# Runs of two indirect transfers between pauses, in place of four, in a mixture-of-experts kernel

## The chip, the cores and the metric

The program runs on one core of a Trainium2 chip. The metric is the device time of one execution in microseconds (us): 1565.19 us is the median of three executions (1562.95, 1565.19 and 1579.53). A lower time is better.

## The reference

The input is 4096 tokens of 128 features (4 sequences of 1024), in float32. Six layers follow one another, each on a layer norm of its input and each added to it:

```
x = x + 0.5 * gelu_mixture(norm(x))      # 8 experts, two per token
x = x + state_space(norm(x))
x = x + 0.5 * gelu_mixture(norm(x))      # the same weights again
x = x + 0.5 * swiglu_mixture(norm(x))    # 8 experts, two per token
x = x + receptance(norm(x))
x = x + 0.5 * swiglu_mixture(norm(x))    # the same weights again
```

A gelu mixture takes, for each token, the two largest of eight gate logits, a softmax over these two, and the two experts' outputs `gelu(x @ w1 + b1) @ w2 + b2` (hidden width 512), weighted and summed, and then a layer norm with gain and bias. A swiglu mixture does the same with `(silu(x @ w1) * (x @ w3)) @ w2` (hidden width 256), without that last norm.

## The kernel before

The kernel is written engine by engine. TensorE (PE), VectorE (DVE), ScalarE (ACT), GpSimd (POOL) and SyncE (SP) each have a list of instructions in a fixed order, and they meet at semaphores.

**A mixture.** The function `mixture` runs three times: a gelu mixture first, then, after the state-space layer, the joint program (the second gelu mixture and the first swiglu mixture in one loop), and after the receptance layer a last swiglu mixture. The 4096 tokens are 32 groups of 128, cut into four parts for each mixture; the first gelu mixture has parts of 4, 12, 12 and 4 groups, the joint one parts 0 to 3 of 4, 12, 8 and 8 (gelu) and parts 4 to 7 of 8, 8, 8 and 8 (swiglu), and the last 8, 12, 8 and 4. For each part VectorE works out where each of a token's two copies goes in a table of slots in HBM that is ordered by expert (`index`, line L920). POOL then **sends** the part: for each group and each of the two choices, one indirect DMA writes 128 rows of 512 bytes into `slots_x` (L1190). PE works through the table in iterations of four tiles of 128 slots: it turns them (L602, `turn_set`), multiplies by the first weights (L611) and, after ACT's gelu or silu (L708, L712), by the second (L622); VectorE adds the bias (L960), and ACT stores the result to `slots_y` (L718). There are 23 iterations in the first and last mixtures and 46 in the joint one. When a part's tiles are through, POOL **fetches** them: for each group and choice one indirect DMA gathers 128 rows of `slots_y` (L1199). VectorE weights and sums the two choices (`combine`, L996) and, for gelu, finds the norm's variance (L1018), and POOL takes its power of minus a half (L1206).

**What SP does.** In each iteration SP issues four fills of an expert's weights (L507) and one load of the four tiles after next (L499, `xs` from `slots_x`). Before the first load of a part it waits until all sends of that part have landed (L522).

**The order on POOL.** POOL has no loop: its list is written out by hand, from the `power(0)` behind the definitions to the last `fetch`. In the joint program the piece that this text speaks of most is: `final_power(0, 0)` (a wait for VectorE), the fetches of part 1, `power(4)` among them (the scale of the tokens of part 4, which VectorE, PE and VectorE again turn into its `index`), `send(4)`, `power(5)`, `fetch(2, 0)` and `fetch(2, 1)`, `final_power(2, 0)` and `send(5)`. `gate_power` (L1162) is what POOL does behind a send.

**Runs and pauses.** POOL's indirect transfers are not sent in one row: after each `RUN` of them the function `rest` puts one short operation of POOL and waits for its end. In `send` this is tested on the transfer's number `n` (not in part 0, and not ahead of the first), in `fetch` on the group's number `g`. `rest` is a power of 128x4 elements into a tile `pause` that nobody reads (L1177), or, where `shifting` is set and one is still due, one of eight additions of the post-norm bias to `x` (`shift`, L1169), which have to be done anyway in each gelu mixture.

Of the kernel before, what the change touches and what calls it, by code (L numbers as in the profile page):

```python
# [39 lines left out]
MOST = max(max(groups) for groups in ALL_PARTS)  # L40
BODY = 4
UNROLL = 2
RUN = 4


def tiles_of(groups):
# [262 lines left out]
def mixture(nc, name, kinds, x, res, ident, slots_x, slots_y, spare, begun=None, prefetch=(), block_diag=None, out=None, start=None):  # L309
# [38 lines left out]
    with ExitStack() as ctx:  # L348
# [806 lines left out]
        def _(pool):  # L1155
# [16 lines left out]
            def rest(shifting=False):  # L1172

                if gelu and shifting and shifts.n < GROUPS // SUB:
                    shift()
                    return
                rests.step(pool.tensor_tensor(pause[:, :], res["ones"][:, 0:SUB], res["neg_half"][:, 0:SUB], ALU.pow))  # L1177
                rests.settle()

            def send(p, groups=None):  # L1180
# [4 lines left out]
                for g in groups or range(PART_GROUPS[p]):  # L1185
                    for k in range(TOP):
                        n = g * TOP + k
                        if p and n and n % RUN == 0:
                            rest(shifting=p == PARTS - 1)
# [3 lines left out]
            def fetch(p, q, beside_products=True, choices=range(TOP)):  # L1193

                for k in choices:
                    for g in range(q * SUB, (q + 1) * SUB):
                        if beside_products and g % RUN == 0:
                            rest(shifting=p == 1)
# [741 lines left out]
```

## Time and profile before

| | |
|---|---|
| median of three executions | 1565.19 us |
| the profiled execution | 1561.31 us |
| its span | 1559.5 us |
| mean granted TensorE clock in it | 0.867 |
| PE busy | 1090.2 us, 70% |
| POOL busy | 820.8 us, 53% |
| DVE, ACT busy | 764.0 and 551.7 us, 49% and 35% |

The profiled execution is 3.9 us under the median. The span is the time from the first instruction to the last. "Busy" counts an engine's own instructions, not the time its sequencer spends on waits, registers or on issuing transfers. "PE" is the matmuls, "PEld" the loading of their weights, and "SPq", "ACTq" stand for the sequencers of SP and ACT. In a row of a timeline, the bracket gives how long the engine was idle before the instruction and what released it.

### The profile page before, as it was taken

To read this page: it belongs to the slowest core of one execution; us is meant where nothing else is said; L and a number is where in the kernel's file an instruction comes from. 1 tells how busy PE (TensorE), PEld (TensorE's weight loads), DVE (VectorE), ACT (ScalarE), POOL (GpSimd) and SP (SyncE) were. 2 spreads that over 40 slices of the span, in tenths; PEclk is the share of its full clock that TensorE was granted. 3 is DMA by queue.
4 is the path that set the end of the run, shared out by engine and by line. 5 is a ranking of instruction groups with operands and counts; after the bars stand their busy time and mean duration, and the time that the engine had idled before them with its cause. 6 is when DMAs were issued, how large, how long until landed. Compare 5 with 4: busy or idle time off the path is not lost. (4 is left out here: it accounts for less than half of the span.)

```text
span 1559.5 us, 28079 instructions
## 1 busy us (share of the span) xinstructions
PE 1090.2 (70%) x6835; PEld 906.1 (58%) x6836; DVE 764.0 (49%) x2839; ACT 551.7 (35%) x1653; POOL 820.8 (53%) x800
## 2 busy tenths in 40 slices
PE   3678879637566889887675666099889845858772
PEld 2668878533256789776575565044344334758672
DVE  5332325167772233546362522369969965434332
ACT  1334546356323455553131212143244121213231
POOL 3666372631056754576735683455735717673633
PEclk9898999868867999999797977589999966989895
DMA  8746567300023555555544554000000003546663
GB/s 247 240 150 192 195 207 247 113 18 0 0 103 125 168 187 190 180 189 176 170 173 141 175 164 139 27 1 0 1 0 0 0 3 123 198 160 220 197 203 100
DMA packets 198795, 199.74 MB, mean 128 GB/s; under 512 B 22213, under 2 KB 140311, under 8 KB 198679
## 3 DMA queue, kind: packets, MB, share of 16 engines
q1 hardware_dynamic: 123138, 136.22, 25.6%
q0 software_dynamic: 16384, 33.59, 7.1%
q10 hardware_dynamic: 59156, 28.57, 6.4%
q8 instruction: 50, 0.82, 0.2%
q14 instruction: 67, 0.54, 0.1%
HBM read 52.44 MB, written 49.02 MB: 65 GB/s over the span
## 5 line engine op out<-in xcount | busy, mean ns | idle before, releaser
L611 PE MATMUL gelu_hb<-gelu_xsT,gelu_weights 128*128 128x128 f32 x2208 | 325.0, 294 | 21.7 <-issue 19.2
L611 PEld LDWEIGHTS gelu_hb<-gelu_xsT,gelu_weights 128*128 128x128 f32 x2208 | 297.3, 209 | 26.7 <-issue 22.8
L708 ACT ACTIVATE gelu_hid<-gelu_hb,gelu_weights 128x128 f32<-128x128 f32 x736 | 208.7, 376 | 196.2 <-remote 87.1
L622 PE MATMUL gelu_ob<-w,gelu_hid 128*128 x1472 | 212.8, 288 | 25.2 <-issue 15.2
L1190 POOL DMA_INDIRECT slots_x<-gelu_xn,gelu_index x160 | 157.3, 983 | 119.0 <-DVE gelu_index L920 73.5
L622 PEld LDWEIGHTS gelu_ob<-w,gelu_hid 128*128 128x128 f32 x1472 | 193.2, 203 | 30.1 <-issue 29.9
L960 DVE TENSOR_TENSOR gelu_ys<-gelu_ob,bias 128x128 f32<-128x128 f32 x184 | 52.1, 291 | 318.3 <-PE gelu_ob L622 204.4
L602 PE MATMUL gelu_turn<-ident,gelu_xs 128*128 128x128 f32 x276 | 61.5, 308 | 94.1 <-DMA gelu_xs<-slots_x 62.2
L611 PE MATMUL swiglu_hb<-swiglu_xsT,swiglu_weights 128*128 128x128 f32 x736 | 110.7, 300 | 6.6 <-ACT swiglu_xsT L701 6.6
L1199 POOL DMA_INDIRECT gelu_xn<-slots_y,gelu_index x88 | 85.9, 976 | 50.5 <-DMA slots_y<-gelu_ys 24.2
L1851 POOL TENSOR_TENSOR rwkv_tw<-rwkv_tw,rwkv_qr 128x512 f32<-128x512 f32 x64 | 79.4, 1272 | 52.9 <-DVE rwkv_tw L1810 43.9
L611 PEld LDWEIGHTS swiglu_hb<-swiglu_xsT,swiglu_weights 128*128 128x128 f32 x736 | 101.9, 215 | 7.8 <-ACT swiglu_xsT L701 7.3
L951 DVE TENSOR_TENSOR gelu_hid<-gelu_sil,gelu_hb 128x256 f32<-128x256 f32 x92 | 38.2, 418 | 134.6 <-ACT gelu_sil L712 68.5
L701 ACT COPY gelu_xsT<-gelu_turn 128x256 f32<-128x256 f32 x138 | 52.2, 378 | 142.5 <-PE gelu_turn L602 83.7
L951 DVE TENSOR_TENSOR swiglu_hid<-swiglu_sil,swiglu_hb 128x256 f32<-128x256 f32 x92 | 38.5, 419 | 123.6 <-ACT swiglu_sil L712 58.2
L602 PEld LDWEIGHTS gelu_turn<-ident,gelu_xs 128*128 128x128 f32 x276 | 35.8, 156 | 104.8 <-DMA gelu_xs<-slots_x 65.2
L1190 POOL DMA_INDIRECT slots_x<-swiglu_xn,swiglu_index x64 | 62.9, 983 | 53.7 <-DVE swiglu_index L920 35.5
L622 PE MATMUL gelu_ob<-s,gelu_hid 128*128 x368 | 65.9, 308 | 29.8 <-DVE gelu_hid L951 23.1
L712 ACT ACTIVATE gelu_sil<-gelu_hb 128x256 f32<-128x256 f32 x92 | 34.2, 382 | 130.1 <-PE gelu_hb L611 77.9
L712 ACT ACTIVATE swiglu_sil<-swiglu_hb 128x256 f32<-128x256 f32 x92 | 34.8, 383 | 120.7 <-PE swiglu_hb L611 62.5
L1810 DVE TENSOR_TENSOR_SCAN rwkv_tw<-rwkv_qd,rwkv_carry,rwkv_bank_a 128x512 f32<-128x512 f32 x64 | 76.6, 1260 | 0.0
L622 PEld LDWEIGHTS gelu_ob<-s,gelu_hid 128*128 128x128 f32 x368 | 55.6, 216 | 34.6 <-issue 34.4
(372 smaller groups left out, 2050.3 us busy)
## 6 DMA issues: line engine op xcount, KB each, us to landing
gelu_weights<-w SPq DMA_DIRECT2D x184, 258.0 KB
gelu_weights<-s SPq DMA_DIRECT2D x92, 256.0 KB
swiglu_weights<-s SPq DMA_DIRECT2D x92, 256.0 KB
gelu_xs<-slots_x SPq DMA_DIRECT2D x69, 256.0 KB
slots_y<-gelu_ys ACTq DMA_DIRECT2D x138, 128.0 KB
swiglu_xs<-slots_x SPq DMA_DIRECT2D x23, 256.0 KB
slots_y<-swiglu_ys ACTq DMA_DIRECT2D x46, 128.0 KB
slots_x<-zeros SPq DMA_DIRECT2D x2, 1984.0 KB
```

The costliest lines, as they stand in the source:

```text
L602: last = pe.transpose(turn[:, j * P:(j + 1) * P], xs[:, odd * BODY + half * SET + j, :], ident[:, :])
L611: last = pe.matmul(hb[j][:, c * P:(c + 1) * P], weights[:, j, c * P:(c + 1) * P], xsT[j // SET][:, j % SET, :], start=True, stop=True)
L622: last = pe.matmul(o, hid[:, r, c * P:(c + 1) * P], w2[:, bass.ds(e, 1), c, :].rearrange("p a d -> p (a d)"), start=c == 0, stop=c == CH[k ...
L701: act.copy(xsT[half][:, :, :], turn[:, 0:SET * P].rearrange("p (j d) -> p j d", j=SET)).then_inc(set_ready, 1)
L708: last = act.activation(hid[:, j % RING, c * P:(c + 1) * P], hb[j][:, c * P:(c + 1) * P], ACT.Gelu, bias=weights[:, j, FF + c:FF + c + 1])
L712: act.activation(sil[:, j, :], hb[j][:, 0:FI], ACT.Silu).then_inc(sil_ready, 1)
L951: dve.tensor_tensor(hid[:, j % RING, 0:FI], sil[:, j, :], hb[j][:, FI:2 * FI], ALU.mult).then_inc(hid_ready, 1)
L960: dve.tensor_tensor(y, o, res["bias"][:, bass.ds(es[n] * D, D)], ALU.add).then_inc(y_done, 1)
L1190: pool.indirect_dma_start(slots_x[:, :], bass.IndirectOffsetOnAxis(index[p][:, k, g:g + 1], 0), tokens[p][:, g, :], None).then_inc(sent[p] ...
L1199: pool.indirect_dma_start(back[p][k][:, g, :], None, slots_y[0:(SLOT0[p] + PART_TILES[p]) * P, :], bass.IndirectOffsetOnAxis(index[p][:, k ...
L1810: dve.tensor_tensor_scan(tw[b][:, j % 2, 1:TILE + 1], q["d"][b][:, :], bank_a[b][:, :], carry[b][:, j:j + 1], ALU.mult, ALU.add).then_inc( ...
L1851: pool.tensor_tensor(T(b, 2), tw[b][:, j % 2, 0:TILE], q["r"][b][:, :], ALU.mult).then_inc(S["m_done"], 1)
```

## The change

One number changes: the run's length.

```diff
--- before.py
+++ after.py
@@ -40,7 +40,7 @@
 MOST = max(max(groups) for groups in ALL_PARTS)
 BODY = 4
 UNROLL = 2
-RUN = 4
+RUN = 2
 
 
 def tiles_of(groups):
```

`RUN` is read in two lines, the tests in `send` and in `fetch`. The instructions of PE, DVE, ACT and SP stay the same and in the same order. On POOL a pause now follows every second indirect transfer. The pauses of L1177 go from 79 to 185: 26 more in the first gelu mixture, 56 in the joint program and 24 in the last. The 16 additions of L1169 stay, but come earlier, since more places for them come up.

The first place is in the joint program, where the fetches of part 1 end and `power(4)` stands (L1158, 128x8); `raw_s1` and `raw_s3` are the targets of the two choices. Before:

```order
L1199 DMA raw_s1<-slots_y,gelu1_index1 128x128 x4
L1206 TENSOR_TENSOR gelu1_rstd21<-gelu1_ve21,neg_half 128x4
L1169 TENSOR_TENSOR x<-x,post_b 128x512
L1199 DMA raw_s3<-slots_y,gelu1_index1 128x128 x4
L1158 TENSOR_TENSOR gelu1_rstd<-gelu1_ve,neg_half 128x8
L1177 TENSOR_TENSOR gelu1_pause<-ones,neg_half 128x4
L1199 DMA raw_s1<-slots_y,gelu1_index1 128x128 x4
```

And now:

```order
L1177 TENSOR_TENSOR gelu1_pause<-ones,neg_half 128x4
L1199 DMA raw_s1<-slots_y,gelu1_index1 128x128 x2
L1177 TENSOR_TENSOR gelu1_pause<-ones,neg_half 128x4
L1199 DMA raw_s1<-slots_y,gelu1_index1 128x128 x2
L1206 TENSOR_TENSOR gelu1_rstd21<-gelu1_ve21,neg_half 128x4
L1177 TENSOR_TENSOR gelu1_pause<-ones,neg_half 128x4
L1199 DMA raw_s3<-slots_y,gelu1_index1 128x128 x2
L1177 TENSOR_TENSOR gelu1_pause<-ones,neg_half 128x4
L1199 DMA raw_s3<-slots_y,gelu1_index1 128x128 x2
L1158 TENSOR_TENSOR gelu1_rstd<-gelu1_ve,neg_half 128x8
L1177 TENSOR_TENSOR gelu1_pause<-ones,neg_half 128x4
```

Each row of four transfers has become two of two with a pause ahead of each; the addition L1169 that stood here has been done earlier, and pauses stand in its place.

The second place is the send of part 5 in the joint program, around `final_power(2, 1)` (L1206); `slots_x<-raw_s2` is a send. Before:

```order
L1190 DMA slots_x<-raw_s2,gelu1_index5 11776x128 x4
L1177 TENSOR_TENSOR gelu1_pause<-ones,neg_half 128x4
L1190 DMA slots_x<-raw_s2,gelu1_index5 11776x128 x4
L1206 TENSOR_TENSOR gelu1_rstd22<-gelu1_ve22,neg_half 128x4
L1177 TENSOR_TENSOR gelu1_pause<-ones,neg_half 128x4
```

And now:

```order
L1190 DMA slots_x<-raw_s2,gelu1_index5 11776x128 x2
L1177 TENSOR_TENSOR gelu1_pause<-ones,neg_half 128x4
L1190 DMA slots_x<-raw_s2,gelu1_index5 11776x128 x2
L1177 TENSOR_TENSOR gelu1_pause<-ones,neg_half 128x4
L1190 DMA slots_x<-raw_s2,gelu1_index5 11776x128 x2
L1177 TENSOR_TENSOR gelu1_pause<-ones,neg_half 128x4
L1190 DMA slots_x<-raw_s2,gelu1_index5 11776x128 x2
L1206 TENSOR_TENSOR gelu1_rstd22<-gelu1_ve22,neg_half 128x4
L1177 TENSOR_TENSOR gelu1_pause<-ones,neg_half 128x4
```

One pause has become three on the way to L1206, and the send of eight groups as a whole holds seven pauses in place of three.

## Rows read from the trace of the kernel before

**Rows 1.** The page: span; busy us, share and instructions of each engine; one DMA queue.

```profile
span 1559.5 us, 28079 instructions
...
PE 1090.2 (70%) x6835; PEld 906.1 (58%) x6836; DVE 764.0 (49%) x2839; ACT 551.7 (35%) x1653; POOL 820.8 (53%) x800
...
q0 software_dynamic: 16384, 33.59, 7.1%
```

**Rows 2.** Stretches: bounds and length; busy (instructions) of PE, PEld, DVE, ACT, POOL; clock; DMA.

```profile
97.12:280.79 183.67, 154.74 (x1243) 148.81 (x1241) 58.35 (x263) 96.19 (x339) 100.32 (x106) 0.95 0.64 203
506.00:600.05 94.05, 80.86 (x643) 78.06 (x642) 27.37 (x139) 47.61 (x169) 51.81 (x51) 0.93 0.54 180
1354.96:1504.54 149.58, 112.56 (x849) 106.33 (x849) 64.18 (x234) 40.98 (x117) 80.38 (x81) 0.92 0.60 197
179.25:194.94 15.69, 15.43 (x139) 15.20 (x138) 4.57 (x19) 11.02 (x40) 1.29 (x2) 1.00 0.60 199
1411.71:1425.76 14.05, 13.38 (x117) 13.00 (x117) 7.34 (x40) 4.56 (x12) 0.00 (x0) 1.00 0.71 243
```

**Rows 3.** The first three stretches, line L602 (PE, PEld) alone: four transposes an iteration.

```profile
97.12:280.79 183.67, 15.24 (x73) 8.98 (x73) 0.95 0.64 203
506.00:600.05 94.05, 7.91 (x37) 4.72 (x38) 0.93 0.54 180
1354.96:1504.54 149.58, 13.89 (x65) 7.18 (x65) 0.92 0.60 197
```

**Rows 4.** POOL in a run: start, length, operation, idle before and its releaser.

```profile
101.00 0.96 POOL L1190 DMA_INDIRECT slots_x<-gelu_xn,gelu_index  x1 [0.30 <-issue]
101.98 1.04 POOL L1177 TENSOR_TENSOR gelu_pause<-ones,neg_half 128x4 f32<-128x4 f32 x1
103.31 1.03 POOL L1190 DMA_INDIRECT slots_x<-gelu_xn,gelu_index  x1 [0.29 <-issue]
```

**Rows 5.** All engines around one send: a fill, the run's first transfer, ScalarE after it.

```profile
156.53 9.26 SPq L507 DMA_DIRECT2D gelu_weights<-w  x4
...
157.37 1.00 POOL L1190 DMA_INDIRECT slots_x<-gelu_xn,gelu_index  x1 [10.05 <-DVE gelu_index L920]
...
163.47 0.37 ACT L708 ACTIVATE gelu_hid<-gelu_hb,gelu_weights 128x128 f32<-128x128 f32 x1 [4.14 <-remote]
```

**Rows 6.** Chain of waits, 1450.8 to 1463: start, length, step, before and in a run.

```profile
1450.87 0.04 SPq L521
...
1451.12 0.70 SPq L499
```

**Rows 7.** PE at the first tile of a part: its wait for the load.

```profile
87.41 0.44 PE L602 MATMUL gelu_turn<-ident,gelu_xs 128*128 128x128 f32 x2 [4.65 <-DMA gelu_xs<-slots_x]
...
495.33 0.69 PE L602 MATMUL gelu_turn<-ident,gelu_xs 128*128 128x128 f32 x2 [10.49 <-DMA gelu_xs<-slots_x]
...
754.93 0.69 PE L602 MATMUL gelu_turn<-ident,gelu_xs 128*128 128x128 f32 x2 [4.44 <-DMA gelu_xs<-slots_x]
...
834.44 0.69 PE L602 MATMUL gelu_turn<-ident,gelu_xs 128*128 128x128 f32 x2 [14.73 <-DMA gelu_xs<-slots_x]
...
895.05 0.69 PE L602 MATMUL gelu_turn<-ident,gelu_xs 128*128 128x128 f32 x2 [3.53 <-DMA gelu_xs<-slots_x]
...
1354.96 0.44 PE L602 MATMUL swiglu_turn<-ident,swiglu_xs 128*128 128x128 f32 x2 [0.22 <-DMA swiglu_xs<-slots_x]
```

**Rows 8.** POOL between sends and fetches: waits, and the instruction behind a part's last send.

```profile
83.12 1.04 POOL L1162 TENSOR_TENSOR gelu_e<-e_temp,gelu_diff 128x4 f32<-128x4 f32 x1
...
604.71 1.02 POOL L1206 TENSOR_TENSOR gelu_rstd<-gelu_ve,neg_half 128x4 f32<-128x4 f32 x1 [19.40 <-DVE gelu_ve L1018]
...
664.06 1.00 POOL L1190 DMA_INDIRECT slots_x<-raw_s,gelu_index  x1 [10.53 <-DVE gelu_index L920]
...
724.75 1.06 POOL L1206 TENSOR_TENSOR gelu_rstd<-gelu_ve,neg_half 128x4 f32<-128x4 f32 x1 [8.33 <-DVE gelu_ve L1018]
...
1342.99 1.67 POOL L1162 TENSOR_TENSOR swiglu_e<-e_one,swiglu_diff 128x8 f32<-128x8 f32 x1
```

## The prediction

> **What bounds the kernel now.** Read the page first. No engine is full: PE is busy for 70% of the span and POOL for 53% [rows 1]. So the time is made of stretches, and I went on to the table by stretches [rows 2]. Where POOL does almost nothing, PE is all but full at a granted clock of 1.00: two iterations of the first gelu mixture take 15.69 us, 7.84 each, and two of the last swiglu mixture 14.05, 7.03 each. Where POOL sends and fetches, the same iterations take longer. The transposes, four to an iteration, count the iterations [rows 3]: 18, 9 and 16 in stretches of 183.67, 94.05 and 149.58 us, after the one with which the next iteration begins is taken off. At the quiet rate they would take 141.1, 70.6 and 112.5 us (the gelu rate for the second, which is gelu too). So 42.6, 23.5 and 37.1 us are lost beside POOL's transfers.
>
> The transfers there follow from the code. In the first stretch they are part 2's send (24), part 3's (8), the fetches of parts 0 and 1 (8 and 24) and 7 of part 2's, together 71; in the second 16 and 16 sent and 8 fetched, 40; in the third 16 and 8 sent, 16 and 24 fetched, 64. That is 0.60, 0.59 and 0.58 us lost for each transfer: the same in three places, so I take it as a price, 0.59.
>
> Why they cost anything is seen when the other engines are looked at beside a run [rows 5]. A run of four starts at 157.37; ACT, which had just worked, sits idle for 4.14 us until 163.47, and SP needs 9.26 us for four fills. The chain of waits shows the same from within a run [rows 6]: one step of SP's takes 0.04 us at 1450.87, ahead of the run that begins there, and 0.70 at 1451.12, in it. So while POOL's transfers go out back to back, the other sequencers crawl, and in a pause they run. This is the time that the change works on.
>
> **The change, part by part.** First the period. Inside a run a transfer takes 0.96 us and 0.30 go by ahead of it; a pause takes 1.04 and the next transfer comes 0.29 after it [rows 4]. So transfers start 2.31 us apart over a pause and 1.27 without one, and **each added pause costs POOL 1.04 us**. Runs of four repeat every 3 x 1.27 + 2.31 = 6.1 us, runs of two every 3.6.
>
> *Where PE waits for POOL, that is on the path.* PE's waits at the first tile of a part show it [rows 7]. Part 1 of the first mixture (4.65 us) and of the joint program (10.49) have 24 transfers and now 11 pauses for 5: 6 x 1.04 = 6.2 us each. Parts 6 and 7 (14.73 and 3.53) have 16 transfers and 7 pauses for 3: 4.2 each. Part 5 (4.44) stands behind a longer piece of POOL's list, from 604.71 on. There the fetches of part 1 ahead of `power(4)` get eight pauses in place of four additions, which I price like pauses (4 x 1.04 = 4.2); the last two fetches' 2.1 lie in the wait of 10.53 for part 4's index; `send(4)` gets four more, 4.2, ahead of `power(5)`, with which part 5's routing on VectorE begins; `fetch(2)`'s four lie in the wait of 8.33 before 724.75; `send(5)` adds 4.2 [rows 8]. Sum for part 5: 3 x 4.2 = 12.6. All together: 6.2 + 6.2 + 12.6 + 4.2 + 4.2 = **33.4 us of cost**. Three added pieces I cost at nothing. Behind the wait of 19.40 at 604.71, all that is added before it is hidden. Part 1 of the last mixture ends its send at 1342.99 and PE begins at 1354.96, 12.0 us later, where the first mixture needs 87.41 - 83.12 = 4.3; 6.2 more leaves 1.5 to spare. The fetches at a mixture's end, four added pauses each at most, have POOL waits beside them; without that cover it is 4.2 for each of three.
>
> *Where PE doesn't wait for POOL, the runs are relieved.* This holds for the 71, 40 and 64 transfers above, and for the 32 that are fetched in runs behind 895.05 (parts 4, 5 and half of 6), which I price the same: 207 x 0.59 = 122 us can be won at most. What comes back of it, the trace before doesn't show, as it has no runs of two. From below: if the loss goes with the time for which a run holds the others, little is won. If the crawl lasts from about 1.3 us after a run's first start (157.37 to the start of ACT's idle time at 159.33 is 2.0, so 1.3 to 2.0) to the return at 163.47, it is 4.1 to 4.8 us of 6.1; a run of two has 2 x 1.27 = 2.5 less, 1.6 to 2.3 of 3.6. For each transfer that is 4.8 / 4 = 1.20 and now 2.3 / 2 = 1.15 by the larger numbers, 1.03 and 0.80 by the smaller: 4 to 22% less. I take a tenth, 12 us, as the lower end. From above: a run of four costs 4 x 0.59 = 2.4 us though it holds for 4.1 to 4.8, so about two are bridged by work already handed out. If every pause refilled that, a run of two would cost nothing and all 122 came back. I take 45%, a little under the middle: the pauses are no longer than before, and a step at 0.70 us within a run says that some of the lost work goes on there already. 0.45 x 122 = **54.9 us of gain**.
>
> In sentences by themselves, what the Trainium skill says: "DMA: Bandwidth & Descriptors", section "Queues, rings and completion order", has each DMA engine take turns between the rows of queues packet by packet, and "Issuing engines are not separate DMA queues" has transfers of all engines interleave on the same 16 engines. By that the length of a run would not matter to anyone, the gain would be nothing and the cost would stay. The steps that slow down here are SP's own, not its transfers, which speaks against it as the whole story.
>
> **Sum**: 1561.3 + 33.4 - 54.9 = 1539.8 for the profiled execution. The median stands 3.9 above that execution, so I say **1544**.
>
> **The rivals.**
>
> *Forecast (chance 0.40):* relief of 35 to 60%, 42.7 to 73.2 us: 1525 to 1556 with the 3.9.
>
> *More relief (0.17):* the two us that are bridged do cover a run of two. For it: the held time of a run of two is about what is bridged now. Against: it must be refilled in a pause of the same length. Three quarters come back, 91.5: 1507; at all 122 it is 1477.
>
> *Even (0.22):* relief of a quarter, 30.5, against 33.4: 1568.
>
> *Slower: POOL's own list becomes the bound of the joint program (0.14).* The place is 604.71 to 754.93; the price is `fetch(2)`'s four pauses as well, since the wait of 8.33 moves with VectorE's work instead of swallowing them: 33.4 + 4.2 = 37.6, and the relief is only the tenth, 12.2. 1561.3 + 37.6 - 12.2 + 3.9 = 1591. It makes the change a loss where the relief is below 31% (37.6 of 122). For it: PE waits there already, and POOL's waits are few; against: the loss per transfer is the same in three mixtures, so halving a run should show.
>
> *No relief at all (0.07):* the transfers are slowed by what they share, their bytes and engines, not by their being back to back. For it: fewer pauses or more, the same 33.59 MB move. Against: that queue takes 7.1% of the DMA engines' time [rows 1]. 1561.3 + 33.4 + 3.9 = 1599. It is what the rule named above would give.
>
> **How the numbers follow.** 1% of the time is about 16 us, and is what a measurement of this kernel can tell from no change: faster means below 1549.5, slower above 1580.8. Of the forecast's 0.40 about 0.32 lies below 1549.5, with all 0.17 of more relief: 0.49. Even and the rest: 0.30. The two slower ones: 0.21. The range leaves out the better half of "more relief" and most of "no relief": 1500 to 1592. The faster cases' own range is 1507 to 1550.
>
> **What would show it.** POOL: runs repeating every 3.6 us, and 185 pauses of 1.04. ACT's idle time in runs about 2 us and not 4. The first stretch's 18 iterations in about 164 us (183.67 less 45% of 42.6), the third's 16 in about 133. The loss per transfer at 0.33. PE's waits at part 1 of the first two mixtures 6 us longer, at part 5 about 12 where PE's side did not change. If the iterations take what they took, the step of the relief is wrong; if part 5's wait grows beyond 16 us more than PE's gain accounts for, the sum for POOL's list is. The forecast falls if the sequencers' crawl is per transfer rather than per run.

## The result and the profile after

The changed kernel takes 1495.61 us (median of 10 executions, 1487.45 to 1500.38) where the kernel before takes 1569.69 in the same comparison. The ratio is 0.9525, with a 95% interval of 0.9491 to 0.9560: **4.75% faster**. The forecast was 1544 with a range of 1500 to 1592. The direction was right; the gain was over three times what I said (74 us in place of 21), and the time lies below the range.

The profiled execution has a span of 1492.9 us, 66.6 less than before. Its page, in the lines that answer to [rows 1]:

```profile
span 1492.9 us, 28185 instructions
...
PE 1038.6 (70%) x6835; PEld 866.6 (58%) x6836; DVE 770.2 (52%) x2839; ACT 556.0 (37%) x1653; POOL 943.4 (63%) x906
...
q0 software_dynamic: 16384, 33.59, 7.4%
```

PE's 6835 matmuls take 51.6 us less of busy time, and POOL, with 106 more pauses, is busy for 122.6 us more. The share of the queue with the indirect transfers is 7.4% for 7.1: the same bytes.

The next rows answer to [rows 2], for the same iterations (4 to 21, 27 to 35 and 74 to 89 of the 92 in three mixtures, counted from 0). The columns are the bounds of the stretch, its length, and the busy time (instructions) of PE, PEld, DVE, ACT and POOL, then the granted clock, the DMA share and GB/s. A granted clock of 1.00 is the higher of TensorE's two levels, 2.4 GHz, throughout; a lower figure is a mean that includes time at 1.2.

```profile
105.83:273.18 167.35, 145.98 (x1243) 141.73 (x1241) 60.27 (x262) 97.58 (x343) 119.69 (x122) 0.97 0.70 223
501.73:580.62 78.89, 73.24 (x643) 71.52 (x641) 34.21 (x142) 48.45 (x171) 63.86 (x61) 1.00 0.64 216
1316.19:1440.72 124.53, 105.63 (x848) 100.35 (x849) 58.15 (x208) 41.96 (x117) 100.00 (x98) 0.96 0.72 237
```

The 18, 9 and 16 iterations take 167.35, 78.89 and 124.53 us where they took 183.67, 94.05 and 149.58. The same 643 matmuls in the second stretch are busy for 73.24 us at a granted clock of 1.00, for 80.86 at 0.93. So of the 15.2 us won there 7.6 are PE's own faster work, and 7.5 are shorter idle time.

POOL in a run, to be held against [rows 4], and ACT beside it, against [rows 5]:

```profile
112.98 1.03 POOL L1190 DMA_INDIRECT slots_x<-gelu_xn,gelu_index  x1 [0.29 <-POOL gelu_pause L1177]
114.32 0.96 POOL L1190 DMA_INDIRECT slots_x<-gelu_xn,gelu_index  x1 [0.30 <-issue]
115.30 1.04 POOL L1177 TENSOR_TENSOR gelu_pause<-ones,neg_half 128x4 f32<-128x4 f32 x1
116.63 1.03 POOL L1190 DMA_INDIRECT slots_x<-gelu_xn,gelu_index  x1 [0.29 <-POOL gelu_pause L1177]
```

```profile
112.39 0.37 ACT L708 ACTIVATE gelu_hid<-gelu_hb,gelu_weights 128x128 f32<-128x128 f32 x1 [2.10 <-PE gelu_hb L611]
```

A transfer starts 1.34 us after the one before and 2.31 over a pause, so the runs repeat every 3.65 us as worked out. ACT's idle time in this one run is 2.10 us; [rows 5] has 4.14 in a run of four, at another place of the same mixture.

The waits of PE at the first tile of a part, the six rows that answer to [rows 7]:

```profile
95.20 0.69 PE L602 MATMUL gelu_turn<-ident,gelu_xs 128*128 128x128 f32 x2 [13.19 <-DMA gelu_xs<-slots_x]
...
491.05 0.69 PE L602 MATMUL gelu_turn<-ident,gelu_xs 128*128 128x128 f32 x2 [22.85 <-DMA gelu_xs<-slots_x]
...
732.88 0.69 PE L602 MATMUL gelu_turn<-ident,gelu_xs 128*128 128x128 f32 x2 [13.14 <-DMA gelu_xs<-slots_x]
...
805.80 0.69 PE L602 MATMUL gelu_turn<-ident,gelu_xs 128*128 128x128 f32 x2 [21.54 <-DMA gelu_xs<-slots_x]
...
869.60 0.69 PE L602 MATMUL gelu_turn<-ident,gelu_xs 128*128 128x128 f32 x2 [16.06 <-DMA gelu_xs<-slots_x]
...
1316.19 0.69 PE L602 MATMUL swiglu_turn<-ident,swiglu_xs 128*128 128x128 f32 x2 [10.30 <-DMA swiglu_xs<-slots_x]
```

They have grown from 4.65, 10.49, 4.44, 14.73, 3.53 and 0.22 us to 13.19, 22.85, 13.14, 21.54, 16.06 and 10.30, together from 38.1 to 97.1. Two more places cost time that my sum puts at nothing. In the first gelu mixture iteration 17 takes 19.18 us where it took 8.27 (its neighbours take 8 to 9):

```profile
228.84 1.06 POOL L1206 TENSOR_TENSOR gelu_rstd<-gelu_ve,neg_half 128x4 f32<-128x4 f32 x1
...
229.93 1.14 DVE L1035 SCALAR_TENSOR_TENSOR x<-gelu_back_small,gelu_rstd,x 128x128 f32<-128x128 f32 x4 [15.00 <-POOL gelu_rstd L1206]
...
230.99 0.48 DVE L960 TENSOR_TENSOR gelu_ys<-gelu_ob,bias 128x128 f32<-128x128 f32 x2
...
231.82 2.07 PE L622 MATMUL gelu_ob<-w,gelu_hid 128*128 x8 [7.68 <-DVE gelu_ys L960]
```

VectorE sits 15.00 us in front of the last addition of part 0 (L1035) until POOL has got to the power for it (L1206), which stands in POOL's list behind all three fetches of part 1. VectorE's list is in order, so the bias of the next tiles (L960) waits behind it, and PE's second products (L622) behind that.

And at the end of the joint program POOL itself is the bound. Before, it had waited 24.23 us for the last tiles:

```profile
975.85 1.35 POOL L1199 DMA_INDIRECT gelu_xn<-slots_y,gelu_index  x1 [24.23 <-DMA slots_y<-gelu_ys]
...
995.72 0.96 POOL L1199 DMA_INDIRECT gelu_xn<-slots_y,gelu_index  x1 [0.30 <-issue]
```

Now it runs without a wait to its last fetch:

```profile
956.53 0.95 POOL L1199 DMA_INDIRECT gelu_xn<-slots_y,gelu_index  x1 [0.30 <-issue]
```

PE begins the last iteration of the joint program 53.0 us earlier than before (910.29 for 963.29), and the last fetch starts only 39.2 us earlier (956.53 for 995.72).

**Where the 66.6 us come from.** The starts of PE's first tiles in the six rows above, against [rows 7], split the span into seven pieces. Beside what each gained stands what the prediction's sum holds for it: 45% of 0.59 us for each transfer that it counts there, less the pauses that it puts on the path at the piece's end.

| piece, up to | in the sum, us | measured, us |
|---|---|---|
| part 1 of the first mixture | -6.2 | -7.8 |
| part 1 of the joint program (71 transfers) | 18.9 - 6.2 = 12.7 | 12.1 |
| part 5 (40) | 10.6 - 12.6 = -2.0 | 17.8 |
| part 6 | -4.2 | 6.6 |
| part 7 | -4.2 | -3.2 |
| part 1 of the last mixture (32) | 8.5 | 13.3 |
| the end (64) | 17.0 | 27.8 |
| all | 21.6 | 66.6 |

Of the 45 us between the two sums, 30.6 lie in the pieces up to parts 5 and 6, and 10.8 behind the last gate. On the way to part 5 POOL had four waits before: 19.40, 10.53 and 8.33 us [rows 8], and this one:

```profile
631.09 1.08 POOL L1206 TENSOR_TENSOR gelu_rstd<-gelu_ve,neg_half 128x4 f32<-128x4 f32 x1 [6.46 <-DVE gelu_ve L1018]
```

Now there are two:

```profile
585.33 1.02 POOL L1206 TENSOR_TENSOR gelu_rstd<-gelu_ve,neg_half 128x4 f32<-128x4 f32 x1 [6.61 <-DVE gelu_ve L1018]
...
637.11 1.00 POOL L1190 DMA_INDIRECT slots_x<-raw_s,gelu_index  x1 [3.01 <-DVE gelu_index L920]
```

VectorE releases POOL at 585.33 where it was 604.71, 19.4 us earlier, as much earlier as PE stands at the end of the second stretch (580.62 for 600.05). From there to PE's first tile of part 5 it took 150.2 us and takes 147.6. POOL's list has 18 more pauses in it, 18.0 us (additions in a pause's place counted with them), and the three waits behind the first fall from 25.3 us to 3.0. Up to part 6 it is alike; before, and now:

```profile
804.28 1.06 POOL L1206 TENSOR_TENSOR gelu_rstd<-gelu_ve,neg_half 128x4 f32<-128x4 f32 x1 [25.68 <-DVE gelu_ve L1018]
```

```profile
771.30 1.06 POOL L1206 TENSOR_TENSOR gelu_rstd<-gelu_ve,neg_half 128x4 f32<-128x4 f32 x1 [10.36 <-DVE gelu_ve L1018]
```

Seen from PE, each piece holds both signs. Its waits at the gates take 59.0 us more, iteration 17 10.9 and the joint program's end 53.0 - 39.2 = 13.8: 83.7 together. So what came back beside the transfers is about 66.6 + 83.7 = 150 us, more than the 122 that the prediction took as the most. Not all of the 83.7 is a price of the pauses: part of it is that PE comes to a gate earlier.

### The profile page after: what moved, and what is told of

Same layout as the page of the kernel before. It is cut to its first block and busy times, and to the rows that moved or that the text cites. A ratio compares the mean times of both kernels' runs of the same rounds, so it can differ in the third digit from the quotient of the medians.

```text
span 1492.9 us, 28185 instructions
## 1 busy us (share of the span) xinstructions
PE 1038.6 (70%) x6835; PEld 866.6 (58%) x6836; DVE 770.2 (52%) x2839; ACT 556.0 (37%) x1653; POOL 943.4 (63%) x906
## 5 line engine op out<-in xcount | busy, mean ns | idle before, releaser
L611 PE MATMUL gelu_hb<-gelu_xsT,gelu_weights 128*128 128x128 f32 x2208 | 309.4, 286 | 11.8 <-issue 11.6
L611 PEld LDWEIGHTS gelu_hb<-gelu_xsT,gelu_weights 128*128 128x128 f32 x2208 | 284.6, 202 | 14.6 <-issue 13.4
L622 PE MATMUL gelu_ob<-w,gelu_hid 128*128 x1472 | 202.6, 282 | 8.3 <-DVE gelu_ys L960 7.7
L622 PEld LDWEIGHTS gelu_ob<-w,gelu_hid 128*128 128x128 f32 x1472 | 186.9, 199 | 8.7 <-issue 8.6
L960 DVE TENSOR_TENSOR gelu_ys<-gelu_ob,bias 128x128 f32<-128x128 f32 x184 | 51.9, 290 | 251.6 <-PE gelu_ob L622 213.9
L1177 POOL TENSOR_TENSOR gelu_pause<-ones,neg_half 128x4 f32<-128x4 f32 x140 | 146.8, 1048 | 6.8 <-DMA slots_y<-gelu_ys 4.0
L602 PE MATMUL gelu_turn<-ident,gelu_xs 128*128 128x128 f32 x276 | 59.5, 300 | 116.4 <-DMA gelu_xs<-slots_x 105.5
L602 PEld LDWEIGHTS gelu_turn<-ident,gelu_xs 128*128 128x128 f32 x276 | 34.2, 151 | 126.5 <-DMA gelu_xs<-slots_x 112.7
L611 PE MATMUL swiglu_hb<-swiglu_xsT,swiglu_weights 128*128 128x128 f32 x736 | 103.5, 287 | 2.2 <-issue 1.5
L611 PEld LDWEIGHTS swiglu_hb<-swiglu_xsT,swiglu_weights 128*128 128x128 f32 x736 | 94.8, 202 | 3.6 <-issue 3.3
L1190 POOL DMA_INDIRECT slots_x<-swiglu_xn,swiglu_index x64 | 64.1, 1001 | 26.5 <-issue 12.4
L1158 POOL TENSOR_TENSOR gelu_rstd<-gelu_ve,neg_half 128x8 f32<-128x8 f32 (+2 forms) x12 | 19.8, 1649 | 94.4 <-DVE gelu_ve L825 94.3
L622 PE MATMUL swiglu_ob<-s,swiglu_hid 128*128 x368 | 59.9, 288 | 11.5 <-DVE swiglu_hid L951 11.0
```

The costliest lines, as they stand in the source:

```text
L602: last = pe.transpose(turn[:, j * P:(j + 1) * P], xs[:, odd * BODY + half * SET + j, :], ident[:, :])
L611: last = pe.matmul(hb[j][:, c * P:(c + 1) * P], weights[:, j, c * P:(c + 1) * P], xsT[j // SET][:, j % SET, :], start=True, stop=True)
L622: last = pe.matmul(o, hid[:, r, c * P:(c + 1) * P], w2[:, bass.ds(e, 1), c, :].rearrange("p a d -> p (a d)"), start=c == 0, stop=c == CH[k ...
L960: dve.tensor_tensor(y, o, res["bias"][:, bass.ds(es[n] * D, D)], ALU.add).then_inc(y_done, 1)
L1190: pool.indirect_dma_start(slots_x[:, :], bass.IndirectOffsetOnAxis(index[p][:, k, g:g + 1], 0), tokens[p][:, g, :], None).then_inc(sent[p] ...
```

## The experiments

Two theories stood at the start. By the **length of the run**, the other engines lose what a run of POOL's transfers holds them beyond some work already handed out, so a run of two costs much less than half a run of four. By the **pace**, it is how many transfers fall into a stretch of time, and pauses help only by thinning them out. A third question was whether the pauses that PE waits for can be taken out again.

The kernel before took 1563 to 1570 us in three of the comparisons and 1601 to 1609 in two others. Each comparison is on one chip, so times are compared on one chip, or by their ratio to the kernel before there.

### Runs of four at the pace of runs of two

The edit, on the changed kernel (and the same second pause behind an addition):

```diff
-RUN = 2
+RUN = 4
...
                 rests.step(pool.tensor_tensor(pause[:, :], ...))
                 rests.settle()
+                rests.step(pool.tensor_tensor(pause[:, :], ...))
+                rests.settle()
```

> Runs of four, but two pauses behind each, so that POOL moves four transfers in about 7.3 us, as many per us as runs of two do, and has as many pauses. If the loss comes from the length of the unbroken run (work handed out bridges about 2 us of each, a run of four holds for 4 to 5), the iterations beside it still lose 0.45 to 0.6 us per transfer where runs of two lose 0.2, PE's waits for sends are as long as with runs of two, and the time is about 1550 to 1580. If the loss comes only from how many transfers fall into a stretch of time, it loses about 0.2 per transfer and the time is 1490 to 1505.

1551.86 us, 0.9646 (0.9577 to 0.9715) of the kernel before. The nine iterations 27 to 35 of the joint program, as in the second row above:

```profile
515.09:606.21 91.12, 78.25 (x643) 75.31 (x642) 27.57 (x138) 47.33 (x169) 59.99 (x59) 0.96 0.55 186
```

91.12 us, where runs of four with one pause take 94.05 and runs of two 78.89. With the pace of runs of two, runs of four keep most of the loss in these iterations: (91.12 - 70.6) / 40 = 0.51 us per transfer against 0.59 and 0.21. The first and the third stretch take 184.30 and 141.50 us, where runs of four with one pause took 183.67 and 149.58 and runs of two 167.35 and 124.53. So in the stretches it is mostly the length of the run that decides.

The whole time says less. On this chip two pauses behind each run of four give 57.5 us against the kernel before (1609.39), and runs of two with one more edit (iteration 17's, below) 61 us more (1490.64). The kernel before was traced only on a chip where it takes 1561 us, so where these 57.5 us lie is not shown, and with them how much of the whole gain a slower pace alone would bring.

### Runs of one and of eight

```diff
-RUN = 2
+RUN = 1
...
-                            rest(shifting=p == PARTS - 1)
+                            rest(shifting=p == PARTS - 1 and n % 2 == 0)
```

> A pause behind every transfer. By the length of the run the loss per transfer falls from 0.2 to about 0.1 or nothing, at most 20 to 40 us over the stretches that don't wait for POOL; POOL's list gets about 260 more pauses of 1.04 us, 12 in each part 1's send (12.5 us), 8 in parts 5 to 7 (8.3 each) and more behind them, some 50 to 80 us on the path. Sum: slower than runs of two by 20 to 50, 1515 to 1545. If pauses were no cost, 1460 to 1475.

```diff
-RUN = 2
+RUN = 8
...
-                        if p and n and n % RUN == 0:
+                        if p and n and n % (4 if p == PARTS - 1 else RUN) == 0:
...
-                        if beside_products and g % RUN == 0:
+                        if beside_products and g % (4 if p == 1 else RUN) == 0:
```

> Runs of eight, except where the additions to x take the pause's place (they stay at every fourth). By the length of the run a run of eight holds for 9 to 10 us and bridges about 2: 0.9 us lost per transfer for 0.59 with runs of four, some 30 to 50 us more over the transfers concerned, less 10 to 20 us of pauses on the path: 1580 to 1610. By the number of transfers in a stretch of time alone, which rises by a fifteenth: about 1560 to 1570, the same as runs of four.

Runs of one take 1701.99 us, 1.060 (1.053 to 1.066) of the kernel before, runs of eight 1693.64, 1.056 (1.048 to 1.064). Both are slower, for opposite reasons. The same nine iterations with runs of one:

```profile
575.28:650.43 75.15, 72.28 (x643) 71.49 (x642) 27.77 (x138) 48.97 (x169) 65.34 (x63) 1.00 0.65 217
```

and with runs of eight:

```profile
555.84:662.69 106.85, 85.20 (x642) 81.42 (x641) 27.87 (x139) 48.49 (x169) 49.88 (x49) 0.86 0.47 159
```

With runs of one PE hardly loses anything beside the transfers (75.15 us for nine iterations, 70.6 when quiet), and the whole kernel waits for POOL: at part 1 of the joint program PE waits

```profile
564.50 0.69 PE L602 MATMUL gelu_turn<-ident,gelu_xs 128*128 128x128 f32 x2 [39.40 <-DMA gelu_xs<-slots_x]
```

39.40 us where it had waited 10.49. My expectation had the relief right and the price of POOL's list far too low. With runs of eight the iterations take 106.85 us, 0.91 per transfer, at a granted clock of 0.86, and PE no longer waits at part 1 at all. That expectation was right in kind and low in size.

### A shorter pause

```diff
-pool.tensor_tensor(pause[:, :], res["ones"][:, 0:SUB], res["neg_half"][:, 0:SUB], ALU.pow)
+pool.tensor_tensor(pause[:, 0:1], res["ones"][:, 0:1], res["neg_half"][:, 0:1], ALU.pow)
```

> Runs of two, with the pause's power on one column in place of four. By the powers on 4 and 8 columns (1.04 and 1.65 us) it should take about 0.6 us, 0.45 less for each of 185 pauses. If only the break between runs counts and not its length, the loss beside the transfers stays at 0.2 us each and POOL's list is shorter by some 80 us, of which 30 to 40 lie on the path: 25 to 40 us faster than runs of two. If the other sequencers need the pause's length to hand out their work, the loss rises to 0.3 to 0.5 us per transfer: 10 to 40 us slower.

1497.73 us, 0.956 (0.950 to 0.962), beside runs of two at 1493.46, 0.952 (0.947 to 0.957), on the same chip: no difference. The pause takes 0.58 us in place of 1.05, and both things happened. PE's waits at the six gates are shorter (58.7 us in all, 99.6 with runs of two on this chip), and the iterations longer:

```profile
490.21:573.67 83.46, 75.52 (x643) 73.47 (x641) 31.86 (x139) 47.80 (x169) 58.88 (x61) 0.98 0.59 201
```

83.46 us, 0.32 per transfer. So the pause is not only a break: what POOL's list saves by its being shorter, the iterations lose. As the transfers also follow one another faster here, this run does not tell the pause's length from the pace.

### What the others do in the held time

Two kernels with runs of four get 16 more instructions in each iteration that only count up a semaphore nobody waits for, on SP behind its fills or on ACT behind its stores; a third has SP's 16 with runs of two.

```diff
                     fill(j, experts[j], kinds[fills])
+                    for _ in range(4):
+                        sp.sem_inc(held, 1)
```

```diff
                    .then_inc(stored[odd], 16)
+                for _ in range(8):
+                    act.sem_inc(held, 1)
```

> Runs of four as before, with 16 more instructions of a semaphore on SP in each iteration, behind the four fills (nobody waits for them). Outside runs an instruction of SP's takes 0.07 us with what lies between, so quiet iterations should not change (SP has some 1.5 us to spare in them). If SP's own count of steps in the held time is what makes an iteration beside a run of four take 12 to 14 us, these go up by 1.5 to 4 us each, and the time by 40 to 100 us. If the loss is in the hand-over between PE, ACT and VectorE, they stay, and the time is within 15 us of the kernel before.

> Runs of four as before, with 16 more semaphore instructions on ACT in each iteration, eight behind each store. The same 16 on SP cost 2.2%. If every sequencer's steps count in the held time, 1.5 to 4% slower than the kernel before. If only SP's do (its fills and loads being what PE waits for), within 0.5%.

> Runs of two, with the 16 semaphore instructions on SP. If a stretch beside transfers takes the longer of PE's own time and the time in which SP gets its steps done, and runs of two stand near the point where the two are equal, the 16 steps bring it over: 15 to 60 us slower than runs of two. If runs of two leave SP time to spare, under 8 us.

With them on SP the time is 1.0223 (1.0161 to 1.0285) of the kernel before, with them on ACT 1.017 (1.011 to 1.023). With runs of two, SP's cost 1518.16 us against 1490.41 on the same chip, 27.8 us. The nine iterations with SP's steps and runs of two:

```profile
506.05:591.36 85.31, 75.17 (x642) 73.42 (x641) 33.01 (x139) 48.23 (x169) 64.10 (x61) 0.98 0.59 200
```

and with runs of two alone on the same chip:

```profile
499.24:579.11 79.87, 73.31 (x642) 71.57 (x640) 31.45 (x142) 48.07 (x171) 63.87 (x61) 1.00 0.64 216
```

85.31 us for 79.87. An iteration without transfers takes what it took (7.78 and 7.96 us for iteration 18, which begins at 245.46 and 236.90). So steps of SP that are free in a quiet iteration cost 0.6 us an iteration beside runs of two, and beside runs of four ACT's count as well as SP's. That runs of two stand near the point where the sequencers just keep up with PE fits this; but the 35 us on SP lie between what the two theories of that run expected, and why a run holds the other sequencers at all, no experiment here shows. Nor are the 9.26 us of SP's four fills [rows 5] all slow steps: 4.2 of them are one wait of SP's for ACT, which itself sat idle there.

### Sends alone, fetches alone

```diff
-                        if beside_products and g % RUN == 0:
+                        if beside_products and g % 4 == 0:
```

> Runs of two in the sends alone, the fetches in runs of four as before. If relief and cost both go by the transfer and its place: the relief of the sends is some 55 to 60 us, and their pauses lie where PE waits (parts 1 of three mixtures, 5, 6 and 7 of the joint one) and give back 35 to 45: 1.0 to 1.5% faster than the kernel before, 45 to 60 us slower than runs of two everywhere. If the fetches were the ones that cost, it would be within 15 us of runs of two everywhere.

```diff
-                        if p and n and n % RUN == 0:
+                        if p and n and n % 4 == 0:
```

> Runs of two in the fetches alone, the sends in runs of four. If sends and fetches were separate shares, this would hold what the sends alone did not bring: the sends alone gained nothing, so about the whole, 1490 to 1500. If what the sends lose is that PE waits for them, the fetches alone get their relief without these waits, but the dense iterations beside sends stay at 12 to 14 us: 1515 to 1530.

Runs of two in the sends alone: 1564.05 us, 0.9983 (0.9940 to 1.0026), no gain where 1 to 1.5% were expected. PE's waits at the gates are those of the changed kernel (12.1, 25.6, 10.7, 21.3, 15.4 and 8.0 us), 55 us more than before, and they eat what the sends' runs give (the three stretches take 29 us less). In the fetches alone: 1509.61, 0.9448 (0.9394 to 0.9502), with waits of 1.1, 6.2, 1.4, 15.2, 1.1 and 0.2. That lies between the two expectations and is most of the gain: runs of two everywhere take 1490 to 1496 us on other chips. On this chip, where the kernel before takes 1601, they were not timed, so whether the two parts add up to the whole is not shown.

### Taking the cost out again

The sends that PE waits for go back to runs of four:

```diff
-                        if p and n and n % RUN == 0:
+                        if p and n and n % (4 if p == 1 or p >= 5 else RUN) == 0:
```

> Runs of two, except in the six sends whose end PE waits for with runs of two (part 1 of each mixture, parts 5 to 7 of the joint program), which go in runs of four again. If their added pauses stand on the path one for one, PE's waits there fall by 6.2 us three times and by 4.2 three times, and the time by 25 to 31 us against runs of two. If PE still works in part of that time and loses to the longer runs what the send gains, it is 5 to 15 us.

1468.85 us against 1493.46 for runs of two on the same chip: 24.6 us, just under the 25 to 31 expected. The waits at the gates fall by 61 us in all (99.6 in the trace of runs of two on this chip, 38.8 here), for example at part 1 of the joint program:

```profile
476.29 0.69 PE L602 MATMUL gelu_turn<-ident,gelu_xs 128*128 128x128 f32 x2 [12.62 <-DMA gelu_xs<-slots_x]
```

12.62 us, where the changed kernel's trace has 22.85. The time falls by less than half of that: outside these waits the pieces up to the last gate take 1253.5 us for 1218.1, as PE's work ahead of these gates goes beside runs of four again.

Then the jam in iteration 17:

```diff
             for q in range(QUADS[1]):
                 fetch(1, q)
-            for p in range(2):
-                for q in range(QUADS[p]):
-                    final_power(p, q)
+                if q == 0:
+                    for early in range(QUADS[0]):
+                        final_power(0, early)
+            for q in range(QUADS[1]):
+                final_power(1, q)
```

> Runs of two, and in the first gelu mixture the power of part 0's post-norm stands behind the first fetch of part 1 in place of behind all three. If VectorE's wait of 15.00 us for that power (its output of L960 stands behind it, and PE behind that for 7.7 us) is why iteration 17 takes 19.18 us with runs of two, the iteration falls to 8 to 9 and the time by 8 to 11, to about 1485. If something else holds that iteration, no change, 1495.

The iteration falls from 19.18 to 9.66 us, with the granted clock at 1.00 for 0.73:

```profile
220.18:239.36 19.18, 10.88 (x68) 10.25 (x68) 8.36 (x35) 6.26 (x22) 9.22 (x10) 0.73 0.45 137
```

```profile
220.90:230.56 9.66, 8.10 (x69) 7.67 (x69) 4.16 (x20) 6.91 (x26) 8.10 (x8) 1.00 0.94 301
```

1490.64 us, 0.9279 (0.922 to 0.934) of the kernel before on a chip where that takes 1609; runs of two were not timed there. In the trace the joint program's first iteration starts at 434.95, for 437.81 to 442.51 in three traces of runs of two. So the jam's cause is shown, and what its end is worth in the whole time is a few us that this run does not resolve.

Both together, and both with runs of eight in those sends:

> Runs of two with the two places mended: the six sends that PE waits for in runs of four, and the first mixture's power behind the first fetch of part 1. One gave 25 us against runs of two on its chip, the other took iteration 17 from 19.18 to 9.66 us in the trace. If they are independent places, about 1458 to 1463, 2% faster than runs of two. If the one only moves the wait to the other, 1465 to 1470.

> The same, with runs of eight in those six sends. If PE has nothing to do while it waits for them, each send is another 1 to 2 us shorter, and the time 4 to 8 us below runs of four there. If PE and the routing beside the sends are held by the longer runs, as in the kernel with runs of eight, it is 10 to 30 us slower than runs of four there.

> Runs of two, beside the next three on their chip. 0.94 to 0.96 of the kernel before if the gain does not depend on the chip; lower, 0.93, where the kernel before is slow (1600 us), if a chip's differences are in what runs of four lose.

> Both places mended once more, beside runs of two on one chip: 26 to 31 us below runs of two (0.918 of the kernel before on another chip), or, if the second place is worth what its own trace shows (9.5 us of which 5 were left at the next mixture's start) and the first 25, 30.

On one chip: both mended 1466.60 us, 0.9177 (0.912 to 0.923), in the lesser of the two expected ranges, but without runs of two beside it there; and with runs of eight 1495.69, 0.938 (0.932 to 0.944). Runs of eight take more than half of PE's waits at the gates away (15.0 us in all, of 34.4) and cost more than that: iteration 1, beside the send of the first mixture's part 1, alone goes from 18.53 us to

```profile
52.18:86.20 34.02, 15.62 (x82) 14.83 (x81) 3.47 (x17) 7.31 (x24) 26.00 (x26) 0.63 0.49 160
```

34.02, at a granted clock of 0.63. On another: both mended 1460.55, 0.9333 (0.928 to 0.939), beside runs of two at 1490.41, 0.9538 (0.948 to 0.959). That is 29.9 us, inside the 26 to 31 expected, **2% faster than the changed kernel** and the best version here. The changed kernel was timed on a chip with the kernel before three times and gave 0.952 to 0.954 of it each time (one of them had this expectation):

> The changed kernel once more, runs of two, beside the others on their chip and beside the kernel before there. Its ratio to the kernel before should be 0.94 to 0.96 whatever the chip; a ratio nearer 1 would mean that the gain hangs on the chip.

But in all three the kernel before takes 1563 to 1570 us. Where it takes 1601, the version with both places mended takes 1466.60 us, nearly what it takes elsewhere (1460.55), so its ratio is 0.9177 there and 0.9333 here, with intervals that do not meet. So the gain depends on the chip, and what differs is the time of the kernel before; why, no run shows.

## Why the prediction was wrong

- **What a run costs the others**: right in kind, too small in size, and this is the first step that failed. I had put the relief at 45% of 122 us, 54.9, between a tenth and all of it. In the three stretches that I had measured, the loss per transfer went from 0.60, 0.59 and 0.58 us to 0.22 (without the 10.9 us of iteration 17; 0.37 with them), 0.21 and 0.19, so about two thirds came back. I had kept below the middle because a pause of the same length would not refill what a run takes. The experiments show a curve, for the nine iterations of the joint program (70.6 us when quiet):

| run and pause | nine iterations, us | granted clock | lost per transfer, us |
|---|---|---|---|
| one, 1.04 us | 75.15 | 1.00 | 0.15 (31 transfers) |
| two, 1.04 us | 78.89 | 1.00 | 0.21 |
| two, 0.58 us | 83.46 | 0.98 | 0.32 |
| four, two pauses | 91.12 | 0.96 | 0.51 |
| four, 1.04 us | 94.05 | 0.93 | 0.59 |
| eight, 1.04 us | 106.85 | 0.86 | 0.91 |

  Each row is one trace, and the kernels ran on several chips. Three more traces of runs of two, on three chips and one of them with iteration 17's edit, have 78.23, 79.87 and 79.86 us, and runs of two in the fetches alone, with these sends in runs of four, 91.70 on a chip where the kernel before takes 1601.

  The lower bound, loss in proportion to the held time, is what fails: between runs of four and two the held time per transfer falls by 4 to 22% in the prediction's own working, and the loss falls to a third. Part of the gain I had not seen as such: half of it in that stretch is PE's own busy time at a higher granted clock, beside shorter idle time (PE idles 21.65, 13.19 and 5.65 us in the stretch with runs of eight, four and two, at 0.86, 0.93 and 1.00). The Trainium skill, "TensorE: Matmul & The Clock Gate", section "What's actually happening", has the clock follow how busy PE is; these rows agree.

- **POOL's path to parts 5 and 6**: this is the second step that failed, and the larger one. With two thirds in place of 45% the sum would still say 1517. It has 12.6 and 4.2 us of cost at these gates and no relief for the transfers between 600.05 and 895.05, because PE waits for POOL there. It took POOL's own waits for VectorE as fixed, to be filled with pauses or not. They shrank as the other engines came forward: 25.3 us to 3.0 on the way to part 5, 25.68 to 10.36 on the way to part 6. So behind the second stretch, up to part 5, the kernel gained 2.6 us where the sum loses 12.6, and up to part 6 6.6 where it loses 4.2: 26.0 of the 45 us that the sum is off.

- **The added pauses**: 1.04 us each was right, and so was the period (3.65 us, 3.6 forecast). At part 1 of the first mixture and at part 7 the path grew by 7.8 and 3.2 us, for 6.2 and 4.2. Three terms put at nothing were not nothing. I took part 1 of the last mixture as covered, by 1.5 us; PE got there so much earlier that it waited 10.30. The jam in iteration 17, 10.9 us, I had not seen at all. The end of the joint program I had costed at nothing, as hidden by POOL's wait there; the wait of 24.23 us was gone when PE came 53 us earlier, and 13.8 us were lost.

- **The rivals**: "more relief" (chance 0.17, 1507) is the nearest. Its mechanism, that what is bridged now covers a run of two, agrees with the curve, though two thirds came back and not three quarters; that its number comes near is in part luck, as it had POOL's path to parts 5 and 6 wrong like the forecast. "POOL's own list becomes the bound of the joint program" happened as well: from 585.33 to part 5 POOL waits only 3.0 us, and at the program's end not at all. It did not make the change slower, since the list starts so much earlier. "No relief" fell: with the same bytes the loss went from 0.91 to 0.15 us per transfer as the runs got shorter. The rule of the Trainium skill set beside it ("DMA: Bandwidth & Descriptors", "Queues, rings and completion order"), that queues take turns packet by packet, would have made the run's length indifferent; here the measurement decides against it as the account of this loss.

- **What was to show it**: runs every 3.6 us and 185 pauses came, and ACT's idle time of 2.10 in one run. The third stretch came out at 124.53 and not at 133, the first at 167.35 for 164, of which 10.9 are the jam; the loss per transfer at 0.21 and not 0.33. PE's waits at part 1 of the first two mixtures grew by 8.5 and 12.4 us for 6, at part 5 by 8.7 for 12.

## What to carry to other kernels

Where a queue's transfers hold up other engines, measure the loss at more than one run length: an average price per transfer, taken at one length, does not scale (0.15 to 0.91 us here). A relief ahead of a wait turns into a longer wait only if the producer comes no earlier. So price each gate by when the consumer will now arrive, and follow the producer back too: it has waits of its own, and the same relief can shorten them. Let only those transfers go fast that someone waits for. An order by hand hides waits that surface when another engine speeds up; a list that sits still for 24 us in one place is not slack to be counted on.

## What the runs showed of the hardware

While POOL emits indirect transfers back to back, steps of SP's sequencer take about 0.7 us, for 0.04 ahead of the run [rows 6], and ACT sat idle for 4.14 us [rows 5]. In each iteration 16 instructions on SP or ACT, which on SP take 0.06 us each in a quiet iteration (18, with runs of four), cost 2.2 or 1.7% of the whole time. In the nine iterations of the table, one pause of 1.04 us after every second transfer, in place of every fourth, took two thirds of the loss away, and a second pause after every fourth took a seventh ((0.59 - 0.51) / 0.59).
